# Attention: four score banks, three single banks for maxima, and weighing in runs of eight tiles

## The chip, the cores and the metric

The kernel runs on one core of a Trainium2 chip. The metric is the device time of one execution in microseconds (us), from the median of several runs. The engines are PE (TensorE), DVE (VectorE), ACT (ScalarE), POOL (GpSimd) and SP (SyncE, which issues most of the transfers). PSUM, where PE writes its results, has eight banks of 512 float32 columns for 128 partitions.

## The reference

Two transformer layers run on 1024 tokens of width 128, with a context of 6404 keys. The change lies in the first part of the first layer, a masked attention of 16 heads of depth 8:

```python
q = _split_heads(Q @ Wq + bq)
k = _split_heads(K @ Wk + bk)
v = _split_heads(V @ Wv + bv)
logits = jnp.einsum('bhqd,bhkd->bhqk', q, k) / jnp.sqrt(jnp.float32(DEPTH))
logits = logits + mask * -1000000000.0
attn = jax.nn.softmax(logits, axis=-1)
ctx = jnp.einsum('bhqk,bhkd->bhqd', attn, v)
```

A mixture of experts, a second cross attention and a second mixture of experts follow; the change touches none of these.

## The kernel before

The attention runs in 32 passes (`PASSES`), one for each head and each half of the tokens (512 queries). A pass walks over 51 key tiles of 128 keys (`KT`), in 13 steps of four tiles, the last of three (`STEPS`, `key_tiles_of`). Before a pass can start, the largest score of each query must be known, since it is subtracted inside the score matmul: three extra rows of the query operand hold it, split into three bf16 parts (the "shift"). So every product of queries and keys is computed twice:

- The **maxima** (`max_pair`, L581): queries are the stationary operand, so a block has 128 queries in the partitions and 512 keys (one step) in the columns, 384 in a pass's last step. Four blocks make a step; DVE reduces them along the columns (`maxima`, L1215). The maxima run 17 steps (`AHEAD`) ahead of the scores. Their counter `m` goes over all steps of all passes.
- The **scores** (`score`, L647): 128 keys in the partitions, 512 queries in the columns. ACT takes the exponential of each tile (L1016) into one of 12 probability buffers (`SLOTS`).
- The **weighing** (`weigh`, `weigh_step`, L654): the values of a tile (9 columns: 8 of the head and a one for the denominator) times its probabilities, float32. Tile `t` writes the column strip `t % 4` (32 partitions each) of bank 7, so four tiles run side by side. At the end of a pass ACT copies bank 7 out (L1001, `copy_acc`), PE adds the four strips (`sums`, L666), and ACT copies the sum (L1006).

The order is written out by hand. On PE, `score_step` issues two scores, a pair of maximum blocks, the other scores and the other pair; then `weigh_step` weighs the four tiles of the step before. Steps are counted from 0. In step 0 of a pass the three tiles left from the pass before are weighed; after step 3's scores come the sums of the pass before, and after step 10's the turn of the next shift (`turn_shift`, L601, whose parts POOL has made from DVE's L1222).

The banks: scores, values, sums and turned shifts share a ring of `RING_BANKS` = 3 (banks 0 to 2). A place number counts them through (`place_score`, `place_sums`, `place_shift`), PE waits until ACT has emptied the place three earlier (`wait_bank`, semaphore `exp_done`). Maxima have four banks, 3 to 6, in two pairs. PE waits until DVE has reduced the pair two earlier (`max_free`), DVE until a pair is full (`max_ready`):

```python
if 2 * m + pair >= 2:
    pe.wait_ge(S["max_free"], 2 * m + pair - 1)
```

Ahead of the loop, keys are made and sent to their buffers by SP (`load_first_keys`, L306) while the first 11 steps of maxima follow them; six more steps come after, each with two groups of value matmuls (`values`, L593).

Of the kernel before, what the change touches and what calls it, by code (L numbers as in the profile page):

```python
# [16 lines left out]
ALU = mybir.AluOpType  # L17
ACT = mybir.ActivationFunctionType
AX = mybir.AxisListType

P = 128
BANK = 512
# [9 lines left out]
STEPS = -(-KT // STEP_TILES)  # L32
# [14 lines left out]
ROW_SHIFT = ROW_MASK + 3  # L47
# [5 lines left out]
HT = HALF // P  # L53
# [1 line left out]
SLOTS = 12  # L55
AHEAD = STEPS + 4
MAX_STEPS = STEPS * PASSES
RING_BANKS = 3
SHIFT0 = 8
LOADS = 16 * len(PAIRS)  # L60

# [37 lines left out]
def build_program(nc, x, ctx_in, mask, wq, bq, wk, bk, wv, bv, wo, bo, ws1, bs1, ws2, bs2, we1, be1, we2, be2,  # L99
                  wr, br, w_sim, b_sim, w_qv, b_qv, gate_w, sh_gate, sh_up, sh_down, rt_gate, rt_up, rt_down, out):  # L100
    ctx = ExitStack()
    with ctx:
        def sb(name, shape, dt=F32):
            return ctx.enter_context(nc.sbuf_tensor(name, shape, dt))

        def sem(name):
            return ctx.enter_context(nc.semaphore(name))
# [32 lines left out]
        kbuf = [kbufs[:, i, :] for i in range(3)]  # L140
        c_nat = kbufs[:, 1:3, :].rearrange("p a n -> p (a n)").bitcast(F32).rearrange("p (t n) -> p t n", n=DIM)
        qbufs = sb("qbufs", [P, 3, HALF], BF16)
        qbuf = [qbufs[:, i, :] for i in range(3)]
# [22 lines left out]
        step_max = sb("step_max", [P, 2, HT, STEPS])  # L166
# [58 lines left out]
        ps = ctx.enter_context(nc.psum_tensor("ps", [P, 8, BANK], F32))  # L225
# [17 lines left out]
        S = {n: sem(n) for n in names}  # L243
# [299 lines left out]
        def _(pe):  # L543
# [18 lines left out]
                pe.matmul(ps[:, 1 + s % 2, 0:w], w_k[:, :], c_T[:, s * BANK:s * BANK + w], start=True, stop=True)\  # L562
                  .then_inc(S["k_ready"], 1)

            def max_pair(m, pair):
                n, s = m // STEPS, m % STEPS
                h, w = n // 2, key_tiles_of(s) * P
                if pair == 0:
                    if h == 0 and n == 0:
                        pe.wait_ge(first_keys[s % 3], LOADS * fills_of(s, 3))  # L570
                    if s == 0:
                        pe.wait_ge(q_loaded[n % 3], LOADS * fills_of(n, 3))
                        if h < 3:
                            pe.wait_ge(kmask_loaded[h], 16)
                        if h:
                            pe.wait_ge(k_loaded[h % 3], LOADS * (h // 3 if h % 3 == 0 else h // 3 + 1))
                if 2 * m + pair >= 2:
                    pe.wait_ge(S["max_free"], 2 * m + pair - 1)
                for k in range(2):
                    t = 2 * pair + k  # L580
                    last = pe.matmul(ps[:, 3 + t, 0:w], qbuf[n % 3][0:ROW_SHIFT, t * P:(t + 1) * P],  # L581
                                     kbuf[h % 3][0:ROW_SHIFT, s * BANK:s * BANK + w], start=True, stop=True)
                last.then_inc(S["max_ready"], 1)

            def wait_bank(place):
                if place >= RING_BANKS:
                    pe.wait_ge(S["exp_done"], place - RING_BANKS + 1)

            def values(c):
                place = place_value(c)  # L590
                wait_bank(place)
                for k in range(key_tiles_of(c)):
                    last = pe.matmul(ps[:, place % RING_BANKS, k * P:(k + 1) * P],  # L593
                                     c_T[:, (4 * c + k) * P:(4 * c + k + 1) * P], w_v[:, :], start=True, stop=True)
                last.then_inc(S["score_ready"], 1)

            def turn_shift(n):
                place = place_shift(n)
                wait_bank(place)
                pe.wait_ge(S["split_done"], n + 1)  # L600
                pe.transpose(ps[0:3 * HT, place % RING_BANKS, 0:P], shift_cols[:, :, :].rearrange("p a t -> p (a t)"),  # L601
                             ident[:, :]).then_inc(S["score_ready"], 1)
# [15 lines left out]
            for c in range(STEPS):  # L618
                keys(c)
                if c + 2 < STEPS:  # L620
                    turn_ctx(c + 2)
                if c == 2:
                    pe.wait_ge(S["qparts_ready"], 2)
                if c >= 2:
                    max_pair(c - 2, 0)
                    max_pair(c - 2, 1)
            pe.wait_ge(S["ctxT_copied"], STEPS)
            pe.wait_ge(S["k_read"], STEPS)
            pe.wait_ge(S["zeros_ready"], 1)
            pe.matmul(ps[:, 7, :], zeros[:, 0:P], zeros[:, :], start=True, stop=True)  # L630
            for m in range(STEPS - 2, AHEAD):
                max_pair(m, 0)
                max_pair(m, 1)
                c = 2 * (m - STEPS + 2)
                values(c)
                values(c + 1)
                if c + 2 == SHIFT0:
                    turn_shift(0)
# [5 lines left out]
            def score(n, t):  # L644
                place = place_score(n, t)
                wait_bank(place)
                pe.matmul(ps[:, place % RING_BANKS, :], kbuf[(n // 2) % 3][0:ROWS, t * P:(t + 1) * P], qbuf[n % 3][0:ROWS, :],  # L647
                          start=True, stop=True).then_inc(S["score_ready"], 1)
# [21 lines left out]
            def score_step(n, s):  # L670
                m = STEPS * n + s + AHEAD
                tiles = key_tiles_of(s)
                for k in range(tiles):
                    score(n, 4 * s + k)
                    if m < MAX_STEPS and k == 1:
                        max_pair(m, 0)
                if m < MAX_STEPS:
                    max_pair(m, 1)

            for n in range(PASSES):  # L680
                pe.wait_ge(shift_loaded[n % 3], 48 * fills_of(n, 3))
                for s in range(STEPS):
                    score_step(n, s)
                    if s == 0 and n:
                        weigh_step(n - 1, STEPS - 1)
                    if s == 3 and n:
                        sums(n - 1)
                    if s == 10 and n + 1 < PASSES:
                        turn_shift(n + 1)
                    if s == 1 and n:  # L690
                        pe.wait_ge(S["acc_copied"], n)
                    if s >= 1:
                        weigh_step(n, s - 1)
            weigh_step(PASSES - 1, STEPS - 1)
            sums(PASSES - 1)
# [6 lines left out]
            for t in range(TT):  # L702
                wait_turned(pe, 2, t)
                last = pe.matmul(ps[:, 2 + t // 4, (t % 4) * P:(t % 4 + 1) * P], turned[:, t * P:(t + 1) * P], w_o[:, :],
                                 start=True, stop=True)
# [6 lines left out]
            for t in range(TT):  # L712
                wait_turned(pe, 3, t)
                last = pe.matmul(ps[:, 4, t * 32:t * 32 + experts0], xnT[:, t * P:(t + 1) * P], w_r[:, :],
                                 start=True, stop=True)
# [14 lines left out]
            for t in range(TT):  # L730
                last = pe.transpose(ps[0:32, 5 + t // 4, (t % 4) * P:(t % 4 + 1) * P], gates[:, t, :], ident[:, :])
            last.then_inc(S["gt_ready"], 1)
            pe.wait_ge(S["gt_copied"], 1)
            for t in range(TT):
                last = pe.matmul(ps[:, 6 + t // 4, (t % 4) * P:(t % 4 + 1) * P], gatesT[:, t * P:(t + 1) * P],
                                 b2_rows[:, :], start=True, stop=True)
# [33 lines left out]
            for t in range(TT):  # L770
                wait_turned(pe, 4, t)
                last = pe.matmul(ps[:, 5, 2 * t:2 * t + 1], xnT[:, t * P:(t + 1) * P], cols[:, 2:3], start=True, stop=True)
# [56 lines left out]
            for t in range(TT):  # L829
                last = pe.matmul(ps[:, 5, 64:65], xn[:, t, :], small[:, 16 + t:17 + t], start=(t == 0), stop=(t == TT - 1))  # L830
# [5 lines left out]
            for t in range(TT):  # L836
# [4 lines left out]
                last = pe.matmul(dst, acc_sb[:, cut], w_feat[:, 2, :], start=False, stop=True)  # L841
# [6 lines left out]
            for t in range(TT):  # L848
                wait_turned(pe, 6, t)
                last = pe.matmul(ps[:, 4, t * 32:(t + 1) * 32], xnT[:, t * P:(t + 1) * P], w_gate1[:, :],  # L850
                                 start=True, stop=True)
# [289 lines left out]
        def _(dve):  # L1141
# [64 lines left out]
                dve.wait_ge(S["k_rest"], s + 1)  # L1206
                dve.tensor_copy(k_parts[:, KPAD + s * BANK:KPAD + s * BANK + w], rest).then_inc(S["k_mid"], 1)

            def maxima(m, pair):
                n, s = m // STEPS, m % STEPS  # L1210
                w = key_tiles_of(s) * P
                if s == 0 and pair == 0 and n >= 2:
                    dve.wait_ge(S["neg_ready"], n - 1)
                dve.wait_ge(S["max_ready"], 2 * m + pair + 1)
                dve.tensor_reduce(step_max[:, n % 2, 2 * pair:2 * pair + 2, s], ps[:, 3 + 2 * pair:5 + 2 * pair, 0:w], AX.X, ALU.max)\  # L1215
                   .then_inc(S["max_free"], 1)

            def maximum(n):
                dve.wait_ge(S["max_free"], 2 * STEPS * (n + 1))
                if n:  # L1220
                    dve.wait_ge(S["split_done"], n)
                dve.tensor_reduce(neg_max[:, :], step_max[:, n % 2, :, :], AX.X, ALU.max, negate=True).then_inc(S["neg_ready"], 1)  # L1222

            for s in range(STEPS):
                split_keys(s)
                if s >= 2:
                    maxima(s - 2, 0)
                    maxima(s - 2, 1)
                if s == 5:
                    dve.tensor_reduce(sel[:, :], ident[:, :].rearrange("p (g d) -> p d g", d=STRIP), AX.X, ALU.add)\  # L1230
                       .then_inc(S["sel_ready"], 1)
            for m in range(STEPS - 2, MAX_STEPS):
                maxima(m, 0)
                maxima(m, 1)
                if m % STEPS == STEPS - 1:
                    maximum(m // STEPS)

# [36 lines left out]
            for t in range(TT):  # L1274
                last = dve.max(top8[:, t, :], lg[:, t, 0:E])
            link(last)
            link(dve.tensor_copy(sel8[:, :, 0:3], top8[:, :, 0:3]))
            for t in range(TT):
                last = dve.match_replace(lg2[:, t, 0:E + 5], sel8[:, t, :], lg[:, t, 0:E + 5], 0.0)
# [116 lines left out]
            for t in range(TT):  # L1396
                last = dve.max(top8[:, t, :], lg[:, t, 0:E1])
# [3 lines left out]
            for t in range(TT):  # L1401
                last = dve.match_replace(lg2[:, t, 0:E1 + 7], sel8[:, t, :], lg[:, t, 0:E1 + 7], 3e38)
# [21 lines left out]
            place = pair_f[:, 0:TT, :]  # L1424
# [92 lines left out]
```

## Time and profile before

| | us |
|---|---|
| median of 3 runs | 1907.36 (1905.61 to 1910.66) |
| the profiled execution | 1906.9 |
| its span, first to last instruction | 1905.3 |
| PE busy | 1738.1 (91%) |
| DVE busy | 1304.9 (68%) |
| ACT busy | 1143.8 (60%) |
| POOL busy | 112.6 (6%) |

The attention loop goes from about 142 us to 1334 us of the span. "PE" is TensorE's matmuls, "PEld" its weight loads, which overlap them. A line number is that of the kernel's source. Matmuls overlap in the pipeline, so the duration of one is longer than the distance from one start to the next. In the timeline, instructions of one kind in a row are merged (x2, x8); "[0.32 <-ACT probs L1016]" says that the engine was idle 0.32 us ahead of the group, until that instruction released it.

### The profile page before, as it was taken

What the parts mean: (1) busy time and instruction counts of PE and PEld (TensorE: products, weight loads), DVE (VectorE), ACT (ScalarE), POOL (GpSimd) and SP (SyncE); (2) the same over time, 40 slices, a digit from 0 to 9 for tenths busy, and PEclk for the clock granted to TensorE, in tenths of its full rate; (3) what the DMA queues carried; (4) which work ended last, traced back from release to release, by engine and by line L of the source; (5) the groups of instructions that cost most, each with busy time, mean ns of one, the idle gap of its engine ahead of it and who ended that gap; (6) DMA issues with size and microseconds to landing.
All of it is one profiled execution on the core that took longest, in us unless ns stands there. A gap on an engine that the chain in (4) does not pass through costs nothing.

```text
span 1905.3 us, 29628 instructions
## 1 busy us (share of the span) xinstructions
PE 1738.1 (91%) x9717; PEld 726.1 (38%) x9718; DVE 1304.9 (68%) x1782; ACT 1143.8 (60%) x2299; POOL 112.6 (6%) x324
## 2 busy tenths in 40 slices
PE   3579999999999999999999999998699899998495
PEld 1242222222222222222222322222566577777253
DVE  4458888888888887888888888871466555564453
ACT  2227777777777777777777777778244466563131
POOL 2110000000000000000000000000000000000232
PEclk8569999999999999999999999999699899998698
DMA  3003102102012021021020110003011000000275
GB/s 106 12 16 38 20 5 23 14 12 22 7 20 23 3 24 20 5 24 14 12 22 8 19 22 3 4 1 124 16 36 36 10 1 0 0 0 1 89 230 157
DMA packets 58662, 56.98 MB, mean 30 GB/s; under 512 B 15641, under 2 KB 54889, under 8 KB 56681
## 3 DMA queue, kind: packets, MB, share of 16 engines
q1 hardware_dynamic: 50355, 46.73, 12.8%
q0 software_dynamic: 2432, 6.30, 1.1%
q10 hardware_dynamic: 5760, 2.49, 0.5%
q8 instruction: 64, 1.05, 0.2%
q14 instruction: 51, 0.42, 0.1%
HBM read 31.61 MB, written 6.37 MB: 20 GB/s over the span
## 4 chain that ended last, share of the span: by engine, by line
PE 82%; SPq 6%; issue 5%; DVE 3%; ACT 3%; DMA 0%; POOL 0%; ACTq 0%; POOLq 0%; DVEq 0%
PE ps L654 21%; PE ps L647 20%; PE ps L581 17%; PE ps L782 4%; PE ps L801 4%; SPq L306 4%; PE ps L744 3%; PE ps L721 3%; PE ps L790 2%; ACT probs L1016 1%; PE ps L666 1%; SPq L301 1%; PE ps L894 1%; PE ps L533 1%; PE ps L593 1%
## 5 line engine op out<-in xcount | busy, mean ns | idle before, releaser
L1215 DVE TENSOR_REDUCE step_max<-ps 128x2 f32<-128x1024 f32 (+1 forms) x832 | 963.3, 1200 | 261.7 <-PE ps L581 261.7
L1016 ACT ACTIVATE probs<-ps 128x512 f32<-128x512 f32 x1632 | 843.5, 604 | 297.3 <-PE ps L647 297.2
L581 PE MATMUL ps<-kbufs,qbufs 75*128 75x512 bf16 (+1 forms) x1664 | 495.8, 381 | 53.2 <-DMA kbufs<-k_parts 53.2
L647 PE MATMUL ps<-qbufs,kbufs 78*128 78x512 bf16 x1632 | 501.2, 382 | 7.3 <-ACT probs L1016 5.5
L654 PE MATMUL ps<-probs,v 128*9 128x512 f32 x3264 | 435.1, 595 | 0.0
L647 PEld LDWEIGHTS ps<-qbufs,kbufs 78*128 78x128 bf16 x1632 | 123.8, 96 | 542.9 <-ACT probs L1016 414.4
L581 PEld LDWEIGHTS ps<-kbufs,qbufs 75*128 75x128 bf16 x1664 | 163.1, 99 | 212.3 <-DMA kbufs<-k_parts 46.9
L1343 DVE COPY probs<-ps 128x512 f32<-128x512 f32 (+1 forms) x104 | 69.7, 671 | 92.1 <-PE ps L790 92.1
L801 PE MATMUL ps<-kbufs,probs 128*128 128x128 f32 (+1 forms) x816 | 109.9, 278 | 0.1
L654 PEld LDWEIGHTS ps<-probs,v 128*9 128x9 f32 x3264 | 49.4, 88 | 154.4 <-ACT probs L1016 128.3
L1069 ACT COPY k_parts<-ps 128x512 f32<-128x512 f32 (+1 forms) x104 | 59.1, 569 | 81.6 <-PE ps L782 80.8
L782 PE MATMUL ps<-c_T,ew 128*128 128x512 f32 (+1 forms) x208 | 105.3, 599 | 0.6 <-POOL ew L492 0.6
L1297 DVE SCALAR_TENSOR_TENSOR res<-ps,gcol,res 128x128 f32<-128x128 f32 x256 | 72.1, 344 | 47.8 <-PE ps L744 47.8
L801 PEld LDWEIGHTS ps<-kbufs,probs 128*128 128x128 f32 (+1 forms) x816 | 100.7, 193 | 1.5 <-DVE probs L1343 0.3
L744 PEld LDWEIGHTS ps<-kbufs,probs 128*128 128x128 f32 x512 | 68.2, 196 | 38.2 <-issue 26.9
L1054 ACT ACTIVATE probs<-ps,b1s 128x512 f32<-128x512 f32 x64 | 43.2, 686 | 63.0 <-PE ps L721 62.9
L1081 ACT ACTIVATE probs<-k_parts,nmax 128x512 f32<-128x512 f32 (+1 forms) x104 | 73.5, 707 | 6.5 <-PE ps L790 5.0
L1323 DVE TENSOR_REDUCE chunk_max<-k_parts 128x1 f32<-128x512 f32 (+1 forms) x104 | 68.1, 655 | 8.3 <-ACT k_parts L1069 8.3
L744 PE MATMUL ps<-kbufs,probs 128*128 128x128 f32 x512 | 70.1, 281 | 3.8 <-ACT probs L1054 3.1
L454 POOL CAST shift_part<-neg_max 128x4 bf16<-128x4 f32 x32 | 6.0, 186 | 1135.6 <-PE ps L647 1122.4
L790 PEld LDWEIGHTS ps<-ident,probs 128*128 128x128 f32 (+1 forms) x408 | 49.5, 141 | 56.4 <-issue 33.6
L790 PE MATMUL ps<-ident,probs 128*128 128x128 f32 (+1 forms) x408 | 62.7, 276 | 8.0 <-ACT probs L1081 7.9
(216 smaller groups left out, 954.7 us busy)
## 6 DMA issues: line engine op xcount, KB each, us to landing
kbufs<-k_parts SPq DMA_DIRECT2D x135, 102.0 KB
kbufs<-in_ctx_dram SPq DMA_DIRECT2D x6, 1024.0 KB, 9.3
v<-L_ffn_routed_gate_w_dram SPq DMA_DIRECT2D x40, 128.0 KB, 2.9
v<-n_L_ffn_routed_up_w_dram SPq DMA_DIRECT2D x40, 128.0 KB, 3.7
v<-L_ffn_routed_down_w_dram POOLq DMA_DIRECT2D x40, 128.0 KB, 4.0
qbufs<-q_parts SPq DMA_DIRECT2D x288, 8.0 KB
kbufs<-in_L_ffn_We_dram SPq DMA_DIRECT2D x62, 64.0 KB, 1.9
xs_sorted<-zeros SPq DMA_DIRECT2D x1, 2560.0 KB, 16.9
```

The source lines that it names most:

```text
L306: sp.dma_start(kbuf[h % 3][r * DH:(r + 1) * DH, lo:hi], k_parts[h * DH:(h + 1) * DH, a * KPAD + lo:a * KPAD + hi]).then_inc(done, 16)
L581: last = pe.matmul(ps[:, 3 + t, 0:w], qbuf[n % 3][0:ROW_SHIFT, t * P:(t + 1) * P], kbuf[h % 3][0:ROW_SHIFT, s * BANK:s * BANK + w], start= ...
L647: pe.matmul(ps[:, place % RING_BANKS, :], kbuf[(n // 2) % 3][0:ROWS, t * P:(t + 1) * P], qbuf[n % 3][0:ROWS, :], start=True, stop=True).th ...
L654: pe.matmul(ps[j * STRIP:j * STRIP + DV, 7, :], v9[:, t, n // 2, :], probs[:, (KT * n + t) % SLOTS, :], start=(t < 4), stop=(t >= KT - 4), ...
L744: last = pe.matmul(ps[:, 2 + half, t * P:(t + 1) * P], hid[half][:, t * P:(t + 1) * P], w2s[:, slot, :], start=True, stop=True)
L782: pe.matmul(ps[:, c % 2, 0:width(c)], ew[:, :], c_T[:, c * BANK:c * BANK + width(c)], start=True, stop=True)\
L790: last = pe.transpose(ps[0:w, 2 + c % 2, k * P:(k + 1) * P], probs[:, c % 2, k * P:k * P + w], ident[:, :])
L801: last = pe.matmul(ps[:, 4, 0:P], probs[0:w, 2 + c % 2, k * P:(k + 1) * P], c_nat[0:w, 4 * c + k, :], start=(c == 0 and k == 0), stop=(c = ...
L1016: act.activation(probs[:, u % SLOTS, :], ps[:, place % RING_BANKS, :], ACT.Exp, scale=SCALE)\
L1081: act.activation(probs[:, c % 2, 0:w], sims[:, c * BANK:c * BANK + w], ACT.Exp, bias=nmax1[:, 0:1], accum_out=dens[:, c:c + 1]).then_inc(S ...
L1215: dve.tensor_reduce(step_max[:, n % 2, 2 * pair:2 * pair + 2, s], ps[:, 3 + 2 * pair:5 + 2 * pair, 0:w], AX.X, ALU.max)\
L1297: last = dve.scalar_tensor_tensor(out=res[:, tt, :], in0=ps[:, 2 + half, t * P:(t + 1) * P], scalar=gcol[:, k, tt:tt + 1], in1=res[:, tt, ...
```

## The change

The ring of scores gets a fourth bank (0 to 3). The maxima get three single banks (4 to 6) in place of two pairs: each block waits for its own bank and announces itself, and DVE reduces the blocks one at a time. On PE, scores and maxima alternate one by one. Weighing happens in steps 2, 4 to 12, after the step's scores, with the eight tiles of the two steps before; the three tiles of a pass's last step are weighed in step 0 of the next pass as before.

```diff
-RING_BANKS = 3
+RING_BANKS = 4
+MAX_BANKS = 3
...
-            def max_pair(m, pair):
+            def max_block(m, t):
...
-                if 2 * m + pair >= 2:
-                    pe.wait_ge(S["max_free"], 2 * m + pair - 1)
-                for k in range(2):
-                    t = 2 * pair + k
-                    last = pe.matmul(ps[:, 3 + t, 0:w], qbuf[n % 3][0:ROW_SHIFT, t * P:(t + 1) * P],
-                                     kbuf[h % 3][0:ROW_SHIFT, s * BANK:s * BANK + w], start=True, stop=True)
-                last.then_inc(S["max_ready"], 1)
+                place = HT * m + t
+                if place >= MAX_BANKS:
+                    pe.wait_ge(S["max_free"], place - MAX_BANKS + 1)
+                pe.matmul(ps[:, RING_BANKS + place % MAX_BANKS, 0:w], qbuf[n % 3][0:ROW_SHIFT, t * P:(t + 1) * P],
+                          kbuf[h % 3][0:ROW_SHIFT, s * BANK:s * BANK + w], start=True, stop=True).then_inc(S["max_ready"], 1)
...
                 for k in range(tiles):
                     score(n, 4 * s + k)
-                    if m < MAX_STEPS and k == 1:
-                        max_pair(m, 0)
-                if m < MAX_STEPS:
-                    max_pair(m, 1)
+                    if m < MAX_STEPS:
+                        max_block(m, k)
+                if m < MAX_STEPS and tiles < HT:
+                    max_block(m, HT - 1)
...
-                    if s == 1 and n:
+                    if s == 2 and n:
                         pe.wait_ge(S["acc_copied"], n)
-                    if s >= 1:
+                    if s >= 2 and s % 2 == 0:
+                        weigh_step(n, s - 2)
                         weigh_step(n, s - 1)
...
-            def maxima(m, pair):
+            def maxima(m):
                 n, s = m // STEPS, m % STEPS
                 w = key_tiles_of(s) * P
-                if s == 0 and pair == 0 and n >= 2:
+                if s == 0 and n >= 2:
                     dve.wait_ge(S["neg_ready"], n - 1)
-                dve.wait_ge(S["max_ready"], 2 * m + pair + 1)
-                dve.tensor_reduce(step_max[:, n % 2, 2 * pair:2 * pair + 2, s], ps[:, 3 + 2 * pair:5 + 2 * pair, 0:w], AX.X, ALU.max)\
-                   .then_inc(S["max_free"], 1)
+                for t in range(HT):
+                    place = HT * m + t
+                    dve.wait_ge(S["max_ready"], place + 1)
+                    dve.tensor_reduce(step_max[:, n % 2, t, s:s + 1], ps[:, RING_BANKS + place % MAX_BANKS, 0:w], AX.X, ALU.max)\
+                       .then_inc(S["max_free"], 1)
```

The calls ahead of the loop change from two pairs to four blocks in the same way, and the final wait of `maximum` counts four blocks a step.

On PE, in the loop, the order of before repeats this from one weighing to the next (L654 weighing, L647 scores, L581 maxima; the semaphores in brackets are those that the instruction waits for):

```order
L654 MATMUL ps<-probs,v 9x512 [waits exp_done] x4
L647 MATMUL ps<-qbufs,kbufs 128x512 [waits exp_done] x2
L581 MATMUL ps<-kbufs,qbufs 128x512 [waits max_free]
L581 MATMUL ps<-kbufs,qbufs 128x512
L647 MATMUL ps<-qbufs,kbufs 128x512 [waits exp_done] x2
L581 MATMUL ps<-kbufs,qbufs 128x512 [waits max_free]
L581 MATMUL ps<-kbufs,qbufs 128x512
L654 MATMUL ps<-probs,v 9x512 [waits exp_done] x4
```

With the change, PE's order around the start of a pass, from the long run at the end of a pass to the run of three (weighing is L653 now, scores L646):

```order
L653 MATMUL ps<-probs,v 9x512 [waits exp_done] x8
L646 MATMUL ps<-qbufs,kbufs 128x512 [waits exp_done,shift_loaded1]
L581 MATMUL ps<-kbufs,qbufs 128x512 [waits max_free]
L646 MATMUL ps<-qbufs,kbufs 128x512 [waits exp_done]
L581 MATMUL ps<-kbufs,qbufs 128x512 [waits max_free]
L646 MATMUL ps<-qbufs,kbufs 128x512 [waits exp_done]
L581 MATMUL ps<-kbufs,qbufs 128x512 [waits max_free]
L646 MATMUL ps<-qbufs,kbufs 128x512 [waits exp_done]
L581 MATMUL ps<-kbufs,qbufs 128x512 [waits max_free]
L653 MATMUL ps<-probs,v 9x512 [waits exp_done] x3
```

Every maximum block now waits for a bank of its own, where every second one did, and eight tiles are weighed in a row; between two long runs elsewhere in a pass there are sixteen such matmuls of scores and maxima.

On DVE, before, the last keys, then the rest of the first pass's maxima and those of the second (L1222 makes a pass's negated maximum):

```order
L1204 TENSOR_TENSOR probs<-probs,k_parts 128x384
L1207 CAST k_parts<-probs 128x384
L1215 TENSOR_REDUCE step_max<-ps 128x2 x6
L1222 TENSOR_REDUCE neg_max<-step_max 128x4
L1215 TENSOR_REDUCE step_max<-ps 128x2 x26
```

And the same place with the change (the reduction is L1217 now):

```order
L1204 TENSOR_TENSOR probs<-probs,k_parts 128x384
L1207 CAST k_parts<-probs 128x384
L1217 TENSOR_REDUCE step_max<-ps 128x1 x12
L1224 TENSOR_REDUCE neg_max<-step_max 128x4
L1217 TENSOR_REDUCE step_max<-ps 128x1 x52
```

A pass has 52 reductions of one block in place of 26 of two.

## Rows read from the trace of the kernel before

**Rows 1.** The page: busy time by engine, and the chain that ended last by line.
```profile
PE 1738.1 (91%) x9717; PEld 726.1 (38%) x9718; DVE 1304.9 (68%) x1782; ACT 1143.8 (60%) x2299; POOL 112.6 (6%) x324
...
PE ps L654 21%; PE ps L647 20%; PE ps L581 17%; PE ps L782 4%; PE ps L801 4%; SPq L306 4%; PE ps L744 3%; PE ps L721 3%; PE ps L790 2%; ACT probs L1016 1%; PE ps L666 1%; SPq L301 1%; PE ps L894 1%; PE ps L533 1%; PE ps L593 1%
```
**Rows 2.** Stretch of the loop: length, busy PE, PEld, DVE, ACT, POOL, clock, DMA.
```profile
300.00:400.00 100.00, 99.88 (x577) 29.13 (x573) 80.59 (x73) 72.30 (x145) 3.14 (x18) 1.00 0.17 19
```
**Rows 3.** Timeline of one step: start, length, instruction; last row: DVE at 384 columns.
```profile
702.90 0.60 PE L647 MATMUL ps<-qbufs,kbufs 78*128 78x512 bf16 x2
...
703.33 2.06 ACT L1016 ACTIVATE probs<-ps 128x512 f32<-128x512 f32 x4 [1.02 <-PE ps L647]
703.34 0.60 PE L581 MATMUL ps<-kbufs,qbufs 75*128 75x512 bf16 x2
...
703.78 0.60 PE L647 MATMUL ps<-qbufs,kbufs 78*128 78x512 bf16 x2
703.97 0.10 PEld L647 LDWEIGHTS ps<-qbufs,kbufs 78*128 78x128 bf16 x1 [0.32 <-ACT probs L1016]
703.98 2.36 DVE L1215 TENSOR_REDUCE step_max<-ps 128x2 f32<-128x1024 f32 x2 [0.24 <-PE ps L581]
...
704.21 0.59 PE L581 MATMUL ps<-kbufs,qbufs 75*128 75x512 bf16 x2
...
704.74 1.04 PE L654 MATMUL ps<-probs,v 128*9 128x512 f32 x6
...
705.71 0.61 PE L647 MATMUL ps<-qbufs,kbufs 78*128 78x512 bf16 x2
...
706.58 0.83 PE L647 MATMUL ps<-qbufs,kbufs 78*128 78x512 bf16 x2
...
1250.91 1.82 DVE L1215 TENSOR_REDUCE step_max<-ps 128x2 f32<-128x768 f32 x2 [0.35 <-PE ps L581]
```
**Rows 4.** Groups by line and shape: count | busy us, mean ns | idle before.
```profile
L1215 DVE TENSOR_REDUCE step_max<-ps 128x2 f32<-128x1024 f32 x768 | 905.0, 1221 | 247.2 <-PE ps L581 247.2
...
L654 PE MATMUL ps<-probs,v 128*9 128x512 f32 x3264 | 435.1, 595 | 0.0
...
L1323 DVE TENSOR_REDUCE chunk_max<-k_parts 128x1 f32<-128x512 f32 x96 | 64.9, 676 | 8.3 <-ACT k_parts L1069 8.3
...
L1215 DVE TENSOR_REDUCE step_max<-ps 128x2 f32<-128x768 f32 x64 | 58.3, 954 | 14.5 <-PE ps L581 14.5
```
**Rows 5.** PE's timeline of one pass: its weighing in steps 0, 2, 4 to 12.
```profile
667.35 1.04 PE L654 MATMUL ps<-probs,v 128*9 128x512 f32 x6
...
673.20 1.04 PE L654 MATMUL ps<-probs,v 128*9 128x512 f32 x8
...
679.62 1.05 PE L654 MATMUL ps<-probs,v 128*9 128x512 f32 x8
...
685.25 1.04 PE L654 MATMUL ps<-probs,v 128*9 128x512 f32 x8
...
690.77 1.05 PE L654 MATMUL ps<-probs,v 128*9 128x512 f32 x8
...
696.51 1.04 PE L654 MATMUL ps<-probs,v 128*9 128x512 f32 x8
...
701.92 1.04 PE L654 MATMUL ps<-probs,v 128*9 128x512 f32 x8
```
**Rows 6.** Stretch behind the last maxima (as rows 2), and timeline ahead of the loop.
```profile
1305.00:1315.00 10.00, 8.87 (x55) 2.55 (x55) 1.94 (x3) 8.10 (x17) 0.00 (x0) 1.00 1.07 326
...
62.95 62.56 SPq L306 DMA_DIRECT2D kbufs<-k_parts  x90
...
76.47 1.15 POOL L440 TENSOR_TENSOR k_parts<-probs,k_parts 128x512 bf16<-128x512 f32 x1 [12.61 <-DVE k_parts L1207]
...
130.89 1.03 PE L581 MATMUL ps<-kbufs,qbufs 75*128 75x512 bf16 x4
...
133.54 1.03 PE L581 MATMUL ps<-kbufs,qbufs 75*128 75x512 bf16 x4
```

More of the change, by code:

```diff
@@ L563, in keys @@
                   .then_inc(S["k_ready"], 1)
-            def max_pair(m, pair):
+            def max_block(m, t):
                 n, s = m // STEPS, m % STEPS
                 h, w = n // 2, key_tiles_of(s) * P
-                if pair == 0:
+                if t == 0:
                     if h == 0 and n == 0:
@@ L624, in _ @@
                 if c >= 2:
-                    max_pair(c - 2, 0)
-                    max_pair(c - 2, 1)
+                    for t in range(HT):
+                        max_block(c - 2, t)
             pe.wait_ge(S["ctxT_copied"], STEPS)
@@ L631, in _ @@
             for m in range(STEPS - 2, AHEAD):
-                max_pair(m, 0)
-                max_pair(m, 1)
+                for t in range(HT):
+                    max_block(m, t)
                 c = 2 * (m - STEPS + 2)
@@ L674, in score_step @@
                     score(n, 4 * s + k)
-                    if m < MAX_STEPS and k == 1:
-                        max_pair(m, 0)
-                if m < MAX_STEPS:
-                    max_pair(m, 1)
+                    if m < MAX_STEPS:
+                        max_block(m, k)
+                if m < MAX_STEPS and tiles < HT:
+                    max_block(m, HT - 1)
             for n in range(PASSES):
@@ L1207, in split_keys @@
                 dve.tensor_copy(k_parts[:, KPAD + s * BANK:KPAD + s * BANK + w], rest).then_inc(S["k_mid"], 1)
-            def maxima(m, pair):
+            def maxima(m):
                 n, s = m // STEPS, m % STEPS
                 w = key_tiles_of(s) * P
-                if s == 0 and pair == 0 and n >= 2:
+                if s == 0 and n >= 2:
                     dve.wait_ge(S["neg_ready"], n - 1)
-                dve.wait_ge(S["max_ready"], 2 * m + pair + 1)
-                dve.tensor_reduce(step_max[:, n % 2, 2 * pair:2 * pair + 2, s], ps[:, 3 + 2 * pair:5 + 2 * pair, 0:w], AX.X, ALU.max)\
-                   .then_inc(S["max_free"], 1)
+                for t in range(HT):
+                    place = HT * m + t
+                    dve.wait_ge(S["max_ready"], place + 1)
+                    dve.tensor_reduce(step_max[:, n % 2, t, s:s + 1], ps[:, RING_BANKS + place % MAX_BANKS, 0:w], AX.X, ALU.max)\
+                       .then_inc(S["max_free"], 1)
             def maximum(n):
-                dve.wait_ge(S["max_free"], 2 * STEPS * (n + 1))
+                dve.wait_ge(S["max_free"], HT * STEPS * (n + 1))
                 if n:
@@ L1226, in _ @@
                 if s >= 2:
-                    maxima(s - 2, 0)
-                    maxima(s - 2, 1)
+                    maxima(s - 2)
                 if s == 5:
@@ L1232, in _ @@
             for m in range(STEPS - 2, MAX_STEPS):
-                maxima(m, 0)
-                maxima(m, 1)
+                maxima(m)
                 if m % STEPS == STEPS - 1:
```

## Prediction

> **What bounds the kernel now.** I read the page first, to see which engine the end hangs on; then the stretches, to find where; then the timeline of one step, to find what each engine waits for there. PE is busy 1738.1 of the 1905.3 us, DVE 1304.9 and ACT 1143.8, and most of the chain that ended last lies on three lines of the attention loop: weighing (L654), scores (L647), maxima (L581) [rows 1]. In the loop PE is busy 99.88 of 100 us at the full granted clock 1.00 (2.4 GHz), DVE 80.59 [rows 2]. So PE sets the loop's pace, but DVE has under a fifth of its time free: whatever raises DVE's work or delays it must be costed against that margin.
>
> One step in the timeline [rows 3]: the four pairs of matmuls start at 702.90, 703.34, 703.78 and 704.21, so a 512-column matmul takes its place every **0.218 us**. The last one starts at 704.21 + 0.218 = 704.43, weighing at 704.74: **0.31 us** later, where another score would have come after 0.218. Weighing ends in the next score at 705.71: **0.97 us**. Its eight matmuls run in two rounds of four (four column strips side by side): the group lasts 1.04 us and one matmul 0.595 [rows 4], so a round is 1.04 - 0.60 = **0.44 us**. Two rounds are 0.88, and the rest of 0.97 is the way back to scores. The step is 705.71 - 702.90 = 2.81 us.
>
> **The change part by part.**
>
> *Runs of eight.* A long run has four rounds: 0.97 + 2 x 0.44 = 1.85 us in place of two of 0.97. Two steps unhindered are then 15 x 0.218 = 3.27 to the start of the last maximum, + 0.31 + 1.85 = 5.43 us, against 2 x 2.81 = 5.62. That is the saving: 0.19 us per pair of steps, by removing one change to weighing and back.
>
> *Singles on DVE.* A pair of 1024 elements takes 1221 ns, one of 768 takes 954 [rows 4]. Two in a row take 2.36 and 1.82 us, so the next starts 2.36 - 1.22 = 1.14 and 1.82 - 0.95 = 0.87 us after the first [rows 3, 4]: 0.27 us for 256 elements, hence 1.14 - 0.54 = 0.60 for 512. By the duration: 1221 - 2 x 267 = 687 ns, less the overlap of 0.08 us (1.22 - 1.14), is 0.607. I take a **slot of 0.605 us** and a duration of 0.685, which a reduction of one 512-element row from SBUF (676 ns) supports [rows 4]. The slot is bounded below by 0.54, the elements alone, with no fixed part; above by 0.685, with no overlap. Four singles are 2.42 us a step, for two pairs' 2.28.
>
> The Trainium skill (VectorE: DVE Perf Modes, the section on the TRN2 errata) holds that an instruction pays its fixed cost each time and that a table entry for a PSUM source is 120 cycles plus one per element at 0.96 GHz. Worked out from that page, my estimate of the slot is 632 / 0.96 = 0.658 us, and the sum would be near 1985 us; the back-to-back rows show a fixed part of only some 0.06 us and decide.
>
> *Three single banks.* This is where the sum turns. While PE weighs, it fills no maximum bank. Count from the first score of a pair of steps, with DVE idle. The first maximum starts at 0.22, and DVE starts 0.42 us after a maximum's start (703.34 + 0.22 to 703.98) [rows 3]: 0.64. Reductions then start every 0.605 us. Maximum eight needs the bank of maximum five, whose reduction starts at 0.64 + 4 x 0.605 = 3.06 and ends at 3.745. A freed bank reaches the next matmul 0.07 us later, as ACT's does (its work from 703.33 lasts 0.60, and the score waiting for it starts at 703.78 + 0.60 - 0.38 = 704.00) [rows 3]. So maximum eight starts at 3.81 in place of 3.27, weighing at 4.12, and the pair of steps lasts 4.12 + 1.85 = **5.97 us**, not 5.43 and not the 5.62 of before. Before, the same DVE was kept fed, because each step brought four blocks into four banks and weighing stopped it for only 0.97 us. Behind the waiting maximum stand the scores and the weighing on PE's queue; ACT waits for the scores, with time to spare.
>
> One pass, from weighing to weighing, before [rows 3, 5] and after (steps are counted from 0; the last interval of before ends at 704.74):
> - from the run of three to the run in step 2: 5.85 before; 0.97 + 4.12 = 5.09 after; -0.76
> - to step 4, with the sums, which cost 6.42 - 5.63 = 0.79 and let DVE catch up: 6.42; 1.85 + 3.58 + 0.79 = 6.22; -0.20
> - to step 6: 5.63; 5.97; +0.34
> - to step 8, where blocks five to eight are 384 wide (0.13 off block five's reduction, 0.05 off the last matmul): 5.52; 5.79; +0.27
> - to step 10, with the shift, 5.74 - 5.63 = 0.11: 5.74; 6.08; +0.34
> - to step 12, one score fewer, but DVE sets the length: 5.41; 5.97; +0.56
> - to the next run of three: after the long run four scores and four maxima, which three banks let through (the fourth starts at 1.53, its bank is free by 0.64 + 0.755 = 1.40): 2.82; 1.85 + 7 x 0.218 + 0.31 = 3.69; +0.87
>
> Sums: 37.39 before, 38.81 after, **+1.42 us a pass**. Maxima run 17 steps ahead of scores, so they end in step 8 of pass 30 (of 0 to 31); 30.5 passes pay: **+43 us**. The last 1.3 passes have no maxima and are paced by ACT; I put them at nothing, with PE's waits there as cover [rows 6].
>
> *Ahead of the loop.* While keys arrive, SP issues 90 key transfers without a break for 62.56 us, and the parts of step 6 are ready at 77.6 for an issue at 62.95 + 3 x 6.26 = 81.7 (the row begins with step 3) [rows 6]; a fourth maximum that waits a few tenths there is hidden. Without that cover it would cost at most 13 x 0.5. In the four steps with values PE has no break (2.65 us from one to the next) [rows 6]: the fourth maximum, due at 3 x 0.218 = 0.65, waits for 0.42 + 0.755 = 1.18, which adds 0.5 each: **+2 us**.
>
> *Fourth score bank.* It removes a wait of 0.23 us a pass, after the copy of the weighed sums (a pair of scores of 0.83 for 0.60) [rows 3]; the first line of the list has it. The longer runs hold up to 12 probabilities in the 12 slots; ACT's next tile is scored only behind the run that frees its slot, so this adds no wait. SP's query, key and shift waits count the same places.
>
> The sum: 1906.9 (the profiled execution; its span is 1905.3, the median of the runs 1907.36) + 43 + 2 = 1952; with the median 0.5 higher, **1953 us**.
>
> **The rivals.**
>
> *A. DVE keeps up, and the saving stands.* Five of the seven intervals shrink to their PE time (4.55, 5.43, 5.23, 5.54, 5.21) and the pass to 35.87: -1.52 x 30.5 = -46, or 1861 us. For it: PE is the busy engine, and the changes to weighing are in plain sight (0.31 for 0.218). The Trainium skill (TensorEngine Tiling (Array Packing), Key Properties) says that a change of tiling mode drains the engine, which fits that row. Against: maximum eight must be free by 3.27, so 0.64 + 4 slots + 0.755 <= 3.27, a slot of 0.47 or less, and the elements alone take 0.54. Chance 0.09.
>
> *B. Nothing that can be measured.* Twenty slots a pass stand in the sum (five intervals of four), so +1.42 vanishes at 0.605 - 0.07 = 0.534. With 0.54 the sum is +0.12 x 30.5 + 2, or 1913 us. It needs a single row with no fixed part at all. Chance 0.08.
>
> *C. No overlap between singles*, each waiting for its own semaphore: slot 0.685, 20 x 0.08 = +1.6 more a pass, or 49 us: 2002 us. Against: the second pair of [rows 3] waits for its own semaphore too and overlaps. Chance 0.08.
>
> *D. The granted clock falls* where PE now waits 0.54 of 5.97 us. In the stretch behind the maxima PE is busy only 8.87 of 10 us, and the clock stays at 1.00 [rows 6]. A tenth of the loop at 1.2 GHz would add some 100 us to the forecast: 2050. Chance 0.02.
>
> That the change does not do what it says is excluded by the order of instructions.
>
> **How the numbers follow.** The forecast case (slot 0.56 to 0.64) has 0.73. A slot of 0.64 adds 20 x 0.035 x 30.5 = 21 us (1974), one of 0.56 takes 27 off (1926). To hold eight in ten the range goes from 1915, where B begins, to 1990, toward C. Slower is the forecast with C and D: 0.82 or a little over; A alone is faster, 0.09; B 0.08. A difference of about 0.3% (6 us) is what can be told from no change here.
>
> **What would show it.** Right: reductions of 128x512 near 685 ns, spaced 0.6 us; DVE idle about 1 us around each long run (its eighth reduction ends at 4.88 + 0.685 = 5.56, its next first one starts at 5.97 + 0.64 = 6.61); PE's maxima waiting for DVE, seen as a wait of the weight load at L581; long runs of 1.85 us; a pass near 38.8 us. Wrong: a pass under 37.4 us, PE at 99% busy in the loop with no wait at L581, a long run much off 1.85 us, or a granted clock under 1.00 in it.

## The result and the profile after

The changed kernel takes **1948.47 us** (median of 4 runs, 1947.85 to 1950.10), against 1908.69 for the kernel before in the same comparison: a ratio of 1.0215, 95% interval 1.0202 to 1.0228, so slower by about 40 us. The span of its profiled execution is 1947.3 us, 42.0 more than before.

The page of the changed kernel, busy time and the chain that ended last by engine:

```profile
PE 1774.3 (91%) x9718; PEld 747.2 (38%) x9718; DVE 1343.1 (69%) x2614; ACT 1131.5 (58%) x2299; POOL 113.1 (6%) x324
...
PE 78%; DVE 8%; SPq 6%; issue 4%; ACT 2%; DMA 1%; POOL 0%; ACTq 0%; POOLq 0%; DVEq 0%
```

DVE now holds 8% of the chain, for 3% on the page of the kernel before. The same stretch as [rows 2]:

```profile
300.00:400.00 100.00, 99.41 (x554) 30.24 (x553) 81.25 (x136) 69.77 (x141) 2.11 (x12) 1.00 0.19 22
```

Read by busy shares, nothing has happened: PE is still busy 99.41 of 100 us at full clock, DVE 81.25 for 80.59. What changed is the number of matmuls, 554 for 577. A matmul lasts 0.38 us and the next one could start 0.218 us after it, so its length covers part of the next one's wait, and the share hides a loss of 4%. The timeline shows it. Two steps of the changed kernel, from long run to long run (steps 11 and 12 of a pass; L653 weighing, L646 scores, L581 maxima, L1217 their reduction):

```profile
718.24 1.91 PE L653 MATMUL ps<-probs,v 128*9 128x512 f32 x16
...
720.08 0.39 PE L646 MATMUL ps<-qbufs,kbufs 78*128 78x512 bf16 x1
...
720.30 0.38 PE L581 MATMUL ps<-kbufs,qbufs 75*128 75x512 bf16 x1
...
720.72 4.87 DVE L1217 TENSOR_REDUCE step_max<-ps 128x1 f32<-128x512 f32 x8 [1.18 <-PE ps L581]
...
722.07 0.10 PEld L581 LDWEIGHTS ps<-kbufs,qbufs 75*128 75x128 bf16 x1 [0.35 <-DVE step_max L1217]
...
722.66 0.10 PEld L581 LDWEIGHTS ps<-kbufs,qbufs 75*128 75x128 bf16 x1 [0.48 <-DVE step_max L1217]
...
723.26 0.10 PEld L581 LDWEIGHTS ps<-kbufs,qbufs 75*128 75x128 bf16 x1 [0.48 <-DVE step_max L1217]
...
723.86 0.39 PE L581 MATMUL ps<-kbufs,qbufs 75*128 75x512 bf16 x1 [0.21 <-DVE step_max L1217]
...
724.18 1.91 PE L653 MATMUL ps<-probs,v 128*9 128x512 f32 x16
...
726.02 0.39 PE L646 MATMUL ps<-qbufs,kbufs 78*128 78x512 bf16 x1
...
726.66 1.89 DVE L1217 TENSOR_REDUCE step_max<-ps 128x1 f32<-128x512 f32 x3 [1.07 <-PE ps L581]
```

The first five maxima start some 0.44 us apart (720.30 to 722.07). Then the weight loads wait so long for DVE that the last three come 0.59 to 0.60 us apart, at DVE's pace. The eighth starts 723.86 - 720.08 = 3.78 us after the first score, the long run 0.32 later, and it lasts 1.84 us (724.18 to 726.02). Then DVE has stood idle for 1.07 us, its banks empty. Between the two long runs lie 5.94 us.

Groups of the changed kernel by line and shape over the whole run (count | busy us, mean ns | idle before):

```profile
L1217 DVE TENSOR_REDUCE step_max<-ps 128x1 f32<-128x512 f32 x1536 | 941.9, 681 | 257.3 <-PE ps L581 255.2
...
L581 PEld LDWEIGHTS ps<-kbufs,qbufs 75*128 75x128 bf16 x1664 | 160.5, 97 | 456.3 <-DVE step_max L1217 336.2 <-DMA kbufs<-k_parts 44.8 <-issue 15.3
```

A reduction of 512 takes 681 ns; eight in a row take 4.87, so one takes its place every (4.87 - 0.68) / 7 = 0.599 us. Before, the loads of L581 waited 0.8 us in all for DVE; now 336.2.

PE's weighing through the rest of a pass (as [rows 5]; the two long runs above lie between the third and the fourth row):

```profile
700.43 1.90 PE L653 MATMUL ps<-probs,v 128*9 128x512 f32 x16
...
706.37 1.91 PE L653 MATMUL ps<-probs,v 128*9 128x512 f32 x16
...
712.12 1.90 PE L653 MATMUL ps<-probs,v 128*9 128x512 f32 x16
...
727.87 1.04 PE L653 MATMUL ps<-probs,v 128*9 128x512 f32 x6
...
732.94 1.91 PE L653 MATMUL ps<-probs,v 128*9 128x512 f32 x16
...
739.18 1.90 PE L653 MATMUL ps<-probs,v 128*9 128x512 f32 x16
```

From 700.43 to 739.18 a pass takes 38.75 us, 1.36 more than the 37.39 of [rows 3, 5].

### The profile page after: what moved, and what is told of

It is laid out like the page before. It is cut to its first block, busy times and chain, and to the rows that moved or that the text cites. A ratio compares the mean times of both kernels' runs of the same rounds, so it can differ in the third digit from the quotient of the medians.

```text
span 1947.3 us, 30461 instructions
## 1 busy us (share of the span) xinstructions
PE 1774.3 (91%) x9718; PEld 747.2 (38%) x9718; DVE 1343.1 (69%) x2614; ACT 1131.5 (58%) x2299; POOL 113.1 (6%) x324
## 4 chain that ended last, share of the span: by engine, by line
PE 78%; DVE 8%; SPq 6%; issue 4%; ACT 2%; DMA 1%; POOL 0%; ACTq 0%; POOLq 0%; DVEq 0%
PE ps L653 20%; PE ps L581 19%; PE ps L646 17%; DVE step_max L1217 5%; PE ps L782 4%; PE ps L801 4%; SPq L307 4%; PE ps L744 3%; PE ps L721 2%; PE ps L790 2%; PE ps L665 1%; SPq L302 1%; PE ps L894 1%; DMA bo_row<-in_L_xattn_bo_dram 1%; PE ps L592 1%
## 5 line engine op out<-in xcount | busy, mean ns | idle before, releaser
L1217 DVE TENSOR_REDUCE step_max<-ps 128x1 f32<-128x512 f32 (+1 forms) x1664 | 1001.4, 671 | 261.0 <-PE ps L581 258.8
L1016 ACT ACTIVATE probs<-ps 128x512 f32<-128x512 f32 x1632 | 827.9, 619 | 348.2 <-PE ps L646 347.0
L581 PE MATMUL ps<-kbufs,qbufs 75*128 75x512 bf16 (+1 forms) x1664 | 633.6, 385 | 62.6 <-DMA kbufs<-k_parts 50.9
L646 PE MATMUL ps<-qbufs,kbufs 78*128 78x512 bf16 x1632 | 617.4, 381 | 3.4 <-ACT probs L1016 1.3
L653 PE MATMUL ps<-probs,v 128*9 128x512 f32 x3264 | 398.7, 593 | 0.0
L581 PEld LDWEIGHTS ps<-kbufs,qbufs 75*128 75x128 bf16 x1664 | 160.5, 97 | 456.3 <-DVE step_max L1217 336.2
L646 PEld LDWEIGHTS ps<-qbufs,kbufs 78*128 78x128 bf16 x1632 | 161.5, 99 | 302.6 <-issue 157.8
L653 PEld LDWEIGHTS ps<-probs,v 128*9 128x9 f32 x3264 | 69.2, 90 | 181.5 <-issue 93.8
```

The source lines that it names most:

```text
L581: pe.matmul(ps[:, RING_BANKS + place % MAX_BANKS, 0:w], qbuf[n % 3][0:ROW_SHIFT, t * P:(t + 1) * P], kbuf[h % 3][0:ROW_SHIFT, s * BANK:s * ...
L653: pe.matmul(ps[j * STRIP:j * STRIP + DV, 7, :], v9[:, t, n // 2, :], probs[:, (KT * n + t) % SLOTS, :], start=(t < 4), stop=(t >= KT - 4), ...
L1016: act.activation(probs[:, u % SLOTS, :], ps[:, place % RING_BANKS, :], ACT.Exp, scale=SCALE)\
L1217: dve.tensor_reduce(step_max[:, n % 2, t, s:s + 1], ps[:, RING_BANKS + place % MAX_BANKS, 0:w], AX.X, ALU.max)\
```

## The experiments

**Theory 1**: a long run starves DVE; its three (or four) maximum banks run dry while PE weighs, and the last maxima of two steps then wait for reductions. The **rivals**: the singles, with DVE's fixed part paid twice, cost the time whatever the runs; or PE loses it itself, by alternating or in the long runs.

**1. Long runs alone, on the banks of before.** The kernel before, with this edit:

```diff
-                    if s == 1 and n:
+                    if s == 2 and n:
                         pe.wait_ge(S["acc_copied"], n)
-                    if s >= 1:
+                    if s >= 2 and s % 2 == 0:
+                        weigh_step(n, s - 2)
                         weigh_step(n, s - 1)
```

> The kernel before with one part of the change alone: weighing in runs of eight; three score banks and maxima in two pairs of banks stay. Theory 1 (a long run starves DVE, because PE fills no maximum bank while it weighs and DVE has only the banks it was left): also with pairs the fourth pair of two steps must wait for the second one's reduction, which starts at 1.07 + 1.14 = 2.21 us from the first score and ends at 3.43, so the pair starts at 3.50 in place of 3.05 and two steps last about 5.9 us in place of 5.62; 1935 to 1950 us. Rival (the reductions in singles, with their fixed part paid twice, are what costs, and long runs save as intended): two steps last 5.43 us, 1860 to 1880 us.

Measured: 1946.02 us, ratio 1.0200 (1.0178 to 1.0222). Its timeline over two steps, with the weighing at either end of one pass:

```profile
699.20 1.90 PE L654 MATMUL ps<-probs,v 128*9 128x512 f32 x16
...
706.79 0.61 PE L647 MATMUL ps<-qbufs,kbufs 78*128 78x512 bf16 x2
...
707.94 4.62 DVE L1216 TENSOR_REDUCE step_max<-ps 128x2 f32<-128x1024 f32 x4 [1.50 <-PE ps L581]
...
710.35 0.11 PEld L581 LDWEIGHTS ps<-kbufs,qbufs 75*128 75x128 bf16 x2 [0.43 <-DVE step_max L1216]
...
737.62 1.90 PE L654 MATMUL ps<-probs,v 128*9 128x512 f32 x16
```

The fourth pair starts 3.56 us after the first score (3.50 expected), behind DVE. So long runs on the banks of before lose 37 us without a single reduction in singles. Not all of it is DVE's: a pass takes 38.42 us for 37.39, some 30 us over the passes with maxima, and the last two intervals from sums to sums, most of which lie behind the last maxima, take 66.2 us for 58.8. There a long run starves ACT (experiment 6), and three long runs take 3.41, 3.12 and 2.96 us for 1.90, with the granted clock at its lower level (1.2 GHz) in them, some 3.8 of the 7.4 us.

**2. Singles and four score banks without long runs.** The changed kernel with the edit of experiment 1 turned round.

> The changed kernel with weighing after every step, four tiles at a time, as before; four score banks and three single banks for maxima stay. Theory 1: with four blocks a step DVE needs 4 x 0.60 = 2.4 of 2.8 us and three banks let the fourth maximum through in time, so PE sets the pace again: a pass of 37.0 to 37.4 us, 1893 to 1908 us, of which 3 us are lost ahead of the loop. Rival (singles are what costs): 1940 us or more.

Measured: 1899.75 us, ratio 0.9953 (0.9936 to 0.9969): a little faster than before. Weighing in its timeline, one step and one pass:

```profile
702.04 1.05 PE L653 MATMUL ps<-probs,v 128*9 128x512 f32 x8
...
716.96 1.04 PE L653 MATMUL ps<-probs,v 128*9 128x512 f32 x8
...
719.78 1.04 PE L653 MATMUL ps<-probs,v 128*9 128x512 f32 x8
...
739.33 1.04 PE L653 MATMUL ps<-probs,v 128*9 128x512 f32 x8
```

A step is 2.82 us and a pass 37.29. Singles are not what costs. Of the 0.23 us a pass that the fourth score bank was to give back, 0.10 arrive. Most of the 9 us come from the end: the last two intervals from sums to sums take 31.1 and 21.5 us, for 34.0 and 24.8 before. There, with four score banks and short runs, ACT never stands idle (weighing in the last pass; and a stretch as in [rows 2], where the fourth busy time, 10.00 of 10.00 us, is ACT's):

```profile
1310.61 1.05 PE L653 MATMUL ps<-probs,v 128*9 128x512 f32 x8
...
1314.50 1.05 PE L653 MATMUL ps<-probs,v 128*9 128x512 f32 x8
```
```profile
1308.00:1318.00 10.00, 10.00 (x63) 2.15 (x61) 0.00 (x0) 10.00 (x22) 0.00 (x0) 1.00 0.55 165
```

Two steps of the last pass take 3.89 us here, and 2 x 2.38 in the kernel before.

**3. The same eight banks, dealt out otherwise.** The changed kernel with

```diff
-RING_BANKS = 4
-MAX_BANKS = 3
+RING_BANKS = 3
+MAX_BANKS = 4
```

> The changed kernel with the eight banks dealt out differently: three score banks, four single banks for maxima; runs of eight stay. Theory 1: the last maximum of two steps now waits for the reduction of the fourth one in place of the fifth, which ends 0.6 us sooner, at 3.2 us, ahead of the 3.27 us at which PE is there; so DVE no longer sets the length, two steps last 5.45 us, a pass 35.9 us and up to 0.7 more for scores that wait for three banks: 1862 to 1886 us, faster than both. Rival (singles are what costs, or long runs do by themselves): 1940 us or more.

Measured: 1886.62 us, ratio 0.9881 (0.9865 to 0.9898), 0.6 us above what was expected and faster than both kernels. PE's timeline, with the weighing and the last maximum ahead of one, and DVE's:

```profile
701.87 1.90 PE L653 MATMUL ps<-probs,v 128*9 128x512 f32 x16
...
707.00 0.38 PE L581 MATMUL ps<-kbufs,qbufs 75*128 75x512 bf16 x1
707.31 1.90 PE L653 MATMUL ps<-probs,v 128*9 128x512 f32 x16
...
738.28 1.90 PE L653 MATMUL ps<-probs,v 128*9 128x512 f32 x16
```
```profile
704.36 4.87 DVE L1217 TENSOR_REDUCE step_max<-ps 128x1 f32<-128x512 f32 x8 [1.20 <-PE ps L581]
709.79 4.34 DVE L1217 TENSOR_REDUCE step_max<-ps 128x1 f32<-128x512 f32 x8 [0.56 <-PE ps L581]
```

Two steps last 5.44 us (701.87 to 707.31) and a pass 36.41 (701.87 to 738.28). DVE idles 0.56 us around the long run at 707.31, for 1.07 in the changed kernel (1.20 around the one before, which in both kernels follows the sums and finds DVE caught up), and the loads of L581 wait 13.8 us for it over the whole run, for 336.2: one more bank holds the work that it needs. The maximum that was late is the same, its bank comes free one reduction sooner.

**4. The changed kernel with half of DVE's work.** DVE reduces only the first 256 columns of each block; the other keys are left out of the maxima. The edit, in DVE's reduction:

```diff
-... ps[:, RING_BANKS + place % MAX_BANKS, 0:w], AX.X, ALU.max)
+... ps[:, RING_BANKS + place % MAX_BANKS, 0:256], AX.X, ALU.max)
```

> The changed kernel with DVE reducing only the first 256 columns of each block of maxima (the maxima are then those of half the keys); PE, ACT and all waits are unchanged. Theory 1: a reduction takes its slot of 0.33 us in place of 0.60, no maximum waits for DVE, and what is left is the saving of the long runs alone: two steps in 5.43 us, a pass of 35.9, 1862 us. Rival (PE loses the time itself, by alternating scores and maxima or in the long runs): it stays within 1940 to 1950 us.

Measured: 1859.97 us, ratio 0.9738 (0.9722 to 0.9755). A reduction and the waits of the loads, over the whole run, and weighing at either end of two steps:

```profile
L1217 DVE TENSOR_REDUCE step_max<-ps 128x1 f32<-128x256 f32 x1664 | 694.3, 424 | 473.7 <-PE ps L581 459.0
...
L581 PEld LDWEIGHTS ps<-kbufs,qbufs 75*128 75x128 bf16 x1664 | 162.5, 98 | 231.2 <-DMA kbufs<-k_parts 48.8 <-issue 13.9 <-DVE step_max L1217 9.8
```
```profile
731.44 1.90 PE L653 MATMUL ps<-probs,v 128*9 128x512 f32 x16
...
736.87 1.90 PE L653 MATMUL ps<-probs,v 128*9 128x512 f32 x16
```

The wait for DVE falls from 336.2 to 9.8 us, and PE, with the same instructions in the same order, is faster by 88 us. Two steps take 5.43 us and a pass 35.90. The three banks still run dry (DVE is idle 473.7 us in all), but with less work to do DVE makes it up. What the change saves is real, 48 us against the kernel before, some 9 of which come without long runs (experiment 2); the changed kernel pays more than it saves.

**5. The break-even.** As 4, with `0:min(w, 448)`: the last 64 keys of a full step are left out of the maxima.

> The changed kernel with DVE reducing only the first 448 columns of each block (the last 64 keys of a step are left out of the maxima; blocks of 384 are whole); PE, ACT and all waits are unchanged. Theory 1 with its sum: a slot falls from 0.598 to 0.53 us and the reduction by the same 0.067, so five intervals of a pass lose 4 x 0.067 + 0.067 = 0.33 us each (the one with narrow blocks somewhat less): 38.75 - 1.6 = 37.1 us a pass, 48 us off 1948.5, so 1898 to 1908 us, about even with the kernel before: the break-even that the prediction put at a slot of 0.534. Rival (DVE's work is not what sets the length, or only where it is over some share): nothing in proportion, 1860 or 1945 us.

Measured: 1900.21 us, ratio 0.9962 (0.9948 to 0.9976). The reduction over a stretch of the loop, and two long runs in steps 4 and 6:

```profile
L1217 DVE TENSOR_REDUCE step_max<-ps 128x1 f32<-128x448 f32 x1163 | 635.4, 614 | 215.1 <-PE ps L581 215.1
```
```profile
713.86 1.90 PE L653 MATMUL ps<-probs,v 128*9 128x512 f32 x16
719.47 1.90 PE L653 MATMUL ps<-probs,v 128*9 128x512 f32 x16
```

An eighth of DVE's columns is worth 48 us, and two steps take 5.61 us, 0.33 less than 5.94, as the sum of four slots and one reduction has it. The time goes with DVE's slot, not with a share of busy time.

**6. The fast version with short runs at its end.** Experiment 3, and in the steps without maxima weighing after each step:

```diff
-                    if s == 2 and n:
+                    late = STEPS * n + s + AHEAD >= MAX_STEPS
+                    if s == (1 if late else 2) and n:
                         pe.wait_ge(S["acc_copied"], n)
+                    if late and s >= 1:
+                        weigh_step(n, s - 1)
-                    if s >= 2 and s % 2 == 0:
+                    if not late and s >= 2 and s % 2 == 0:
```

> The kernel with three score banks, four single banks for maxima and runs of eight, but runs of four in the last 17 steps, which have no maxima. With runs of eight these steps were paced by ACT, which runs out of three banks of scores while PE weighs: from the sums of pass 30 to the last ones 27.6 us, and 38.2 for the interval before, against 24.8 and 34.0 in the kernel before with runs of four. Theory: short runs give back 4 to 7 us, 1879 to 1883 us. Rival (the loss there comes from the three banks alone or the singles): 1886 us as it was.

Measured: 1876.98 us, ratio 0.9841 (0.9827 to 0.9854), the fastest full kernel here, and 2 us below the range expected. Weighing behind the last maxima, with long runs (experiment 3), and in the last pass with short ones:

```profile
1264.37 3.35 PE L653 MATMUL ps<-probs,v 128*9 128x512 f32 x16
...
1278.65 3.42 PE L653 MATMUL ps<-probs,v 128*9 128x512 f32 x16
...
1286.08 3.12 PE L653 MATMUL ps<-probs,v 128*9 128x512 f32 x16
...
1292.49 1.91 PE L653 MATMUL ps<-probs,v 128*9 128x512 f32 x16
...
1297.68 1.90 PE L653 MATMUL ps<-probs,v 128*9 128x512 f32 x16
```
```profile
1288.37 1.04 PE L653 MATMUL ps<-probs,v 128*9 128x512 f32 x8
...
1290.74 1.04 PE L653 MATMUL ps<-probs,v 128*9 128x512 f32 x8
```

Without maxima to issue, PE is ahead, and ACT is the one that a long run starves: 5.19 us for two steps (1292.49 to 1297.68) against 2 x 2.37, with ACT idle 1.17 us once in two steps against 0.31 in each. The last two intervals between sums fell from 38.2 and 27.6 to 33.4 and 24.8 us: 7.6 of the 10.3 us between the two profiled spans (1885.7 and 1875.3). Of these 7.6 us, 4.2 are the clock's: in experiment 3 three long runs took 3.35, 3.42 and 3.12 us for 1.90, with the granted clock at its lower level in them. The other 3.4 fit the loss of some 0.4 us for every two of the last 17 steps. Another 3.3 us of the 10.3 lie near the start of the loop, below.

## Why the prediction held, and where it did not

1953 us were forecast and 1948.5 measured, inside 1915 to 1990, and by the forecast's mechanism. Rival A (1861 us) named the right saving and the right condition: experiment 4, which meets the condition, gives 1860, with a pass of 35.90 us for the 35.87 of the rival. Rivals B to D fell with the slot of 0.599 us and the clock of 1.00 in the loop. The Trainium skill's table entry for a PSUM source (VectorE: DVE Perf Modes, the section on the TRN2 errata), from which I estimated 0.658 us, is above the measured slot of 0.599 us, and the measurement decides.

Step by step:

- *The slot.* 0.605 taken from two other shapes, 0.599 measured; the duration 0.685 against 0.681.
- *The long run* 1.85 against 1.84 us, *the eighth maximum* 3.81 against 3.78, *two steps* 5.97 against 5.94.
- *The seven intervals* -0.76, -0.20, +0.34, +0.27, +0.34, +0.56, +0.87 against -0.78, -0.18, +0.31, +0.23, +0.38, +0.53, +0.87: +1.42 a pass against +1.36. The slot's 6 ns, four times in five intervals, are 0.12 less; the other terms together give 0.06 back.
- *Ahead of the loop* +2 us. The four steps with values take 3.18 us in place of 2.65, as reckoned. From the first maximum to the first score it is 2.4 us more; another 0.7 lie ahead of the first maximum, where nothing was changed.
- *The end, put at nothing, with PE's waits as cover: this step missed, and it came near nothing by luck.* Two effects that the prediction did not name nearly cancel there. Four score banks keep ACT fed, and two steps of the last pass fall from 2 x 2.38 to 3.89 us (experiment 2). Long runs starve ACT again: 4.70 us in the changed kernel, where ACT is busy only 8.05 of 10 us (rows below). With three banks a long run costs there too, 5.19 us for 2 x 2.37 (experiment 6). So PE's waits are no cover for a long run. The last two intervals from sums to sums take 58.8 us before, 52.6 in experiment 2 and 57.6 in the changed kernel. From first score to last sums the loop went from 1333.02 - 142.27 to 1375.28 - 145.34, 39.2 us more, where 30.5 x 1.36 would be 41.5.

```profile
1358.07 1.90 PE L653 MATMUL ps<-probs,v 128*9 128x512 f32 x16
...
1362.77 1.90 PE L653 MATMUL ps<-probs,v 128*9 128x512 f32 x16
```
```profile
1355.00:1365.00 10.00, 9.32 (x54) 2.28 (x51) 0.00 (x0) 8.05 (x16) 0.00 (x0) 1.00 0.36 110
```

- *The fourth score bank* was credited with 0.23 us a pass. Experiment 2, where it stands with PE at its own pace, keeps 0.10: steps that alternate one by one take 2.82 us, 0.01 more each than in pairs. What the bank gives at the end, most of the 6.2 us of experiment 2, was not in the sum.
- *The sign I listed as wrong* was PE at 99% busy in the loop with no wait at L581. The share did appear (99.41), together with the waits. It could not tell the cases apart; the count of matmuls could. The waits of the loads tell it only in part: in experiment 2 the loads of L581 wait 91.8 us for DVE over the run, and a pass still takes 37.29 us, so most of that is hidden behind matmuls that still run.

That PE's saving per long run comes from draining between two tilings was only argued; the rows show its size, two steps of 5.43 us (experiment 4) for 2 x 2.81.

## What to carry to other kernels

When a producer works in bursts, a consumer off the critical path can come to set the pace. Its work in a period, plus the idle time that the pause leaves it once its buffers are empty, is what to compare with the producer's own period, not busy shares. That its buffers run empty costs nothing by itself, as experiment 4 shows. Here DVE's eight reductions take 4.87 us and the pause leaves it idle for 1.07, which makes 5.94; one more bank takes 0.60 off the idle time, and 5.34 is below the 5.44 that two steps then take. A longer burst and a deeper buffer for the other engine belong in one change: the same eight banks, dealt out three and four, give 1.2% (1.6% with the short end) where four and three cost 2.2%. When the maxima end, the long runs do harm and a fourth score bank helps; a kernel that hands banks over at that point was not run.

## What the runs showed of the hardware that was not expected

In experiment 3's profiled execution the granted clock fell near the start of the loop (length, PE, PEld, DVE, ACT, POOL, clock, DMA):

```profile
142.00:145.00 3.00, 2.23 (x10) 0.57 (x10) 2.23 (x5) 2.99 (x8) 0.00 (x0) 1.00 0.68 70
145.00:148.00 3.00, 3.00 (x9) 0.99 (x8) 2.78 (x5) 2.63 (x6) 0.00 (x0) 0.52 0.34 35
148.00:152.00 4.00, 4.00 (x18) 0.44 (x16) 1.38 (x2) 0.79 (x2) 0.00 (x0) 0.51 0.51 52
```

PE had waited 1.17 us for ACT's first exponentials, until 142.77; from 145 to 152 us it ran at the lower level (1.2 GHz): its first long run took 3.45 us in place of 1.9, and the first sums came 3.3 us later than in experiment 6, which had the same wait of 1.17 us and stayed at 1.00. The kernel before waits longer there, 1.40 us until 144.91, and its clock stays at 1.00 too. So the fall cost some 3 us in that execution, and whether the wait had a part in it is not shown.

Behind the last maxima the clock fell three times in experiment 1 and three times in experiment 3, the two kernels with three score banks and long runs there. In the profiled executions of the six other kernels it stays at 1.00 from the first score to the last sums. Why is open: PE is not busier in the kernel before (8.63 of the 10 us from 1300 to 1310), and its clock does not fall.
